# Last product of two chains in row form, in the node pass of a two-layer GNN kernel

## The diff under test

The last product of each chain is made with the activations as the stationary operand and the weight as the moving one, so that it comes out in rows, into bank 4 (chain d) and bank 7 (chain c). Its bias is put down first by a product of three rows of ones with three bf16 parts of the bias. Gate and relu then work on rows without a bias of their own, the two `back` functions with m = 2 are dropped, and the residual of chain d is added in rows, in two additions.

```diff
-            xT = [ring(f"n_xT{m}_", 4 if 0 < m < 3 else 2) for m in range(4)]
+            xT = [ring(f"n_xT{m}_", 4 if m else 2) for m in range(3)]
             sg = [ring(f"n_sg{m}_", 2) for m in range(3)]
-            zT = [ring(f"n_zT{m}_", 2) for m in range(4)]
+            zT = [ring(f"n_zT{m}_", 2) for m in range(3)]
+            zg = ring("n_zg", 2)
...
+                    def last_product(bank, of, w, bias, ready, left, made):
+                        def fn(g):
+                            p = parts(g)
+                            pe.wait_ge(ready, g.count())
+                            after(pe, left, g)
+                            T.matmul(bank[:, :, :], lhsT=ones3[:, :], rhs=bias, start=True, stop=False, skip_group_check=True)
+                            for k in range(U):
+                                last = T.matmul(bank[0:p, k, :], lhsT=of[g][:, k, 0:p], rhs=w, start=False, stop=True,
+                                                skip_group_check=True)
+                            last.then_inc(made, 1)
+                        return fn
...
-                    unrolled(pe, GT, [(LAG_P[m], product(m)) for m in range(3)]
-                             + [(LAG_B[m], back(m)) for m in range(3)]
+                    d_last = last_product(banks[4], xT[2], gat_w[:, 2, :], brow3[2][:, :, :], d_ad[1], d_sg[2], d_mm[2])
+                    c_last = last_product(banks[7], zT[2], wn[2][:, 0, :], brow7[2][0:3, :, :], c_re[1], c_re[2], c_mm[2])
+                    unrolled(pe, GT, [(LAG_P[0], product(0)), (LAG_P[1], product(1)), (LAG_P[2], d_last)]
+                             + [(LAG_B[m], back(m)) for m in range(2)]
                              + [(6, enter(banks[0], h, done1, d_c0, d_t0))]
-                             + [(LAG_ZP[m], zproduct(m)) for m in range(3)]
-                             + [(LAG_ZB[m], zback(m)) for m in range(3)]
+                             + [(LAG_ZP[0], zproduct(0)), (LAG_ZP[1], zproduct(1)), (LAG_ZP[2], c_last)]
+                             + [(LAG_ZB[m], zback(m)) for m in range(2)]
                              + [(22, enter(banks[1], zr, done2, c_c0, c_t0))], UN)
...
+                    def last_gate(g):
+                        p = parts(g)
+                        a.wait_ge(d_mm[2], g.count())
+                        after(a, d_rw[2], g, 2)
+                        S.activation(sg[2][g][0:p, :, :], banks[4][0:p, :, :], ACT.Sigmoid).then_inc(d_sg[2], 1)
+
+                    def last_relu(g):
+                        p = parts(g)
+                        a.wait_ge(c_mm[2], g.count())
+                        after(a, c_rw[2], g, 2)
+                        S.activation(zg[g][0:p, :, :], banks[7][0:p, :, :], ACT.Relu).then_inc(c_re[2], 1)
...
+                    def add_rows(g):
+                        p = parts(g)
+                        v.wait_ge(d_rw[1], g.count())
+                        after(v, done2, g, UN)
+                        V.tensor_tensor(group_of(of_macro(mid, g), g), ro[1][g][0:p, :, :], group_of(of_macro(xm, g), g),
+                                        ALU.add).then_inc(d_ad[2], 1)
+
+                    def add_gate(g):
+                        p = parts(g)
+                        v.wait_ge(d_ad[2], g.count())
+                        v.wait_ge(d_sg[2], g.count())
+                        V.tensor_tensor(group_of(of_macro(mid, g), g), group_of(of_macro(mid, g), g), sg[2][g][0:p, :, :],
+                                        ALU.add).then_inc(d_rw[2], 1)
...
-                                V.tensor_tensor(ro[4][g][0:p, :, :], banks[5 + m][0:p, :, :],
+                                V.tensor_tensor(ro[4][g][0:p, :, :], zg[g][0:p, :, :],
                                                 group_of(of_macro(mid, g), g), ALU.add).then_inc(c_rw[m], 1)
...
-                    unrolled(v, GT, [(LAG_P[m] + 1, add(m)) for m in range(3)]
+                    unrolled(v, GT, [(LAG_P[0] + 1, add(0)), (LAG_P[1] + 1, add(1)), (LAG_P[2] + 1, add_rows)]
                              + [(1, newton), (0, stats(0, xm, x_ld))]
-                             + [(LAG_B[0], rows_of(0)), (1, newton), (LAG_B[1], rows_of(1)), (LAG_B[2], rows_of(2))]
+                             + [(LAG_B[0], rows_of(0)), (1, newton), (LAG_B[1], rows_of(1)), (LAG_B[2], add_gate)]
```

More of the change, by code:

```diff
@@ L770, in fn @@
                             a.wait_ge(c_mm[m], g.count())
-                            if m < 2:
-                                after(a, c_mm[m + 1], g, 2)
+                            after(a, c_mm[m + 1], g, 2)
                             after(a, c_tr[m], g, 2)
@@ L776, in relu @@
                         return fn
-                    unrolled(a, GT, [(LAG_P[m], gate(m)) for m in range(3)]
+                    unrolled(a, GT, [(LAG_P[0], gate(0)), (LAG_P[1], gate(1)), (LAG_P[2], last_gate)]
                              + [(6, enter(banks[0], xT[0], d_t0, d_c0, d_ad[0], 2)),
                                 (5, apply(0, done1, xm, h, h_st, d_t0))]
-                             + [(LAG_ZP[m], relu(m)) for m in range(3)]
+                             + [(LAG_ZP[0], relu(0)), (LAG_ZP[1], relu(1)), (LAG_ZP[2], last_relu)]
                              + [(22, enter(banks[1], zT[0], c_t0, c_c0, c_mm[0], 2)),
@@ L857, in fn @@
                             v.wait_ge(d_sg[m], g.count())
-                            after(v, d_tr[m], g, 4 if m < 2 else 2)
+                            after(v, d_tr[m], g, 4)
                             V.tensor_tensor(xT[m + 1][g][:, :, 0:p], xT[m][g][:, :, 0:p], sg[m][g][:, :, 0:p],
@@ L870, in fn @@
                             v.wait_ge(d_tr[m], g.count())
[L871 to L877, removed]
-                        return fn
+                            stored(g, r_st[m])
+                            V.tensor_copy(ro[m][g][0:p, :, :], banks[5 + m][0:p, :, :]).then_inc(d_rw[m], 1)
+                        return fn
+                    def add_rows(g):
[10 more added lines that the diff above has]
+                                        ALU.add).then_inc(d_rw[2], 1)
                     def zrows_of(m):
@@ L882, in fn @@
                             p = parts(g)
-                            v.wait_ge(c_tr[m], g.count())
+                            v.wait_ge(c_tr[m] if m < 2 else c_re[2], g.count())
                             stored(g, r_st[2 + m])
```

## The program it belongs to

```python
h = jnp.maximum(_layernorm(x), 0.0)
x = x + gat(h)       # three times: h = h + sigmoid(gat_conv(h, Ws[m]) + bias[m])
h = jnp.maximum(_layernorm(x), 0.0)
x = x + gnn(h)       # three times: h = relu(concat([h, agg]) @ Wn[m] + bn[m])
```

## The kernel as it stood

| what | before |
|---|---|
| time, median of 3 | 6165.44 us |
| profiled execution: time, span | 6162.37 us, 6160.6 us |
| busy share PE / DVE / ACT / POOL, whole span | 81% / 71% / 56% / 69% |
| busy in 0 to 1000 us: PE / DVE / ACT / POOL | 911.39 / 869.60 / 806.22 / 744.17 us |
| granted TensorE clock in 0 to 1000 us, 1000 to 1800 us | 1.00, 0.99 |
| last product of chain d (L694) starts | 1763.0 us |
| GpSimd's last store of look-ups (L670) starts | 1870.5 us |
| VectorE's last addition (L888) starts | 1882.6 us |

### Profiler output for the unedited kernel

How to read it: one execution, slowest core, us unless ns; L and a number is a source line. 1 busy time by engine, 2 the same in 40 slices (tenths; PEclk the granted TensorE clock), 3 DMA queues, 4 the chain that set the end, 5 groups by cost and what they waited for, 6 DMA issues and landing times. The chain is left out here.

```text
span 6160.6 us, 105530 instructions
## 1 busy us (share of the span) xinstructions
PE 4995.6 (81%) x23702; PEld 2996.7 (49%) x23702; DVE 4399.5 (71%) x11923; ACT 3473.3 (56%) x7591; POOL 4257.2 (69%) x4317
## 2 busy tenths in 40 slices
PE   4999999999984678847783777799999997776675
PEld 2666666666651244424442444466656663333332
DVE  7888888888865799858885999666545544444443
ACT  4888888888865866636662566533323323333332
POOL 4777777777875337657756775377677757777777
PEclk9999999999997988868886888899999999999998
DMA  6888888888766657646764888677677765444442
GB/s 200 278 286 290 287 287 290 285 249 244 224 183 198 216 179 208 194 126 204 204 197 140 255 265 257 205 220 223 208 222 237 235 201 141 132 126 130 126 127 88
DMA packets 873056, 1288.61 MB, mean 209 GB/s; under 512 B 290838, under 2 KB 343799, under 8 KB 866139
## 3 DMA queue, kind: packets, MB, share of 16 engines
q1 hardware_dynamic: 729954, 1051.71, 51.2%
q0 software_dynamic: 142688, 232.29, 16.6%
HBM read 634.34 MB, written 654.88 MB: 209 GB/s over the span
## 5 line engine op out<-in xcount | busy, mean ns | idle before, releaser
L1771 POOL DMA_INDIRECT n_xs<-table,n_gi x1176 | 1213.2, 1032 | 569.5 <-issue 342.9
L1477 POOL DMA_INDIRECT g_xs<-table,g_gi x1048 | 1071.9, 1023 | 685.2 <-issue 305.8
L1914 DVE TENSOR_TENSOR_SCAN n_dT<-n_km,n_dT,bank 128x512 f32<-128x512 uint8 x291 | 372.3, 1279 | 1004.8 <-PE bank L1799 997.0
L1874 ACT ACTIVATE n_eT<-bank,edge_b 128x512 f32<-128x512 f32 x294 | 202.1, 687 | 807.8 <-PE bank L1816 807.8
L694 PE MATMUL bank<-n_xT,gat_w 128*128 128x512 f32 (+1 forms) x1176 | 543.4, 598 | 15.7 <-ACT n_xT L755 13.4
L713 PE MATMUL bank<-n_zT,wn 128*128 128x512 f32 (+1 forms) x1176 | 537.1, 592 | 6.6 <-ACT n_zT L755 6.6
L1782 POOL DMA_INDIRECT out_dram<-n_xn,n_eo x392 | 423.0, 1079 | 124.4 <-issue 114.9
L634 POOL DMA_INDIRECT node_map<-p_es x392 | 411.0, 1049 | 119.6 <-issue 116.8
L662 POOL DMA_INDIRECT p_lk<-node_map,p_gi x392 | 393.2, 1003 | 123.7 <-issue 109.4
L629 POOL DMA_INDIRECT p_rows<-in_x_dram,p_es x392 | 389.6, 994 | 124.7 <-issue 113.2
L1590 ACT ACTIVATE g_xw<-g_xs,g_cols 128x128 f32<-128x128 f32 x1176 | 371.0, 387 | 87.4 <-DVE g_cols L1279 52.3
(11 more groups left out here) (274 smaller groups left out, 12212.1 us busy)
## 6 DMA issues: line engine op xcount, KB each, us to landing
table<-n_ro SPq DMA_DIRECT2D x768, 256.0 KB
g_gb<-decays SPq DMA_DIRECT2D x294, 256.0 KB
n_xd<-table SPq DMA_DIRECT2D x294, 256.0 KB
table<-g_xn SPq DMA_DIRECT2D x196, 256.0 KB
g_xo<-table SPq DMA_DIRECT2D x196, 256.0 KB
edge_feats<-n_eT SPq DMA_DIRECT2D x196, 256.0 KB
table<-n_xn SPq DMA_DIRECT2D x196, 256.0 KB
n_ea<-edge_feats SPq DMA_DIRECT2D x196, 256.0 KB
```

The costliest lines, as they stand in the source:

```text
L1477: q.indirect_dma_start(out=xs[g % XR][:, u, :], out_offset=None, in_=tables[l], in_offset=bass.IndirectOffsetOnAxis(ap=gi[(g - G0) % 6][:, ...
L1771: q.indirect_dma_start(out=xs[g][:, u, :], out_offset=None, in_=tables[L], in_offset=bass.IndirectOffsetOnAxis(ap=gi[g][:, u, slot_word:sl ...
L1914: V.tensor_tensor_scan(in_order(dT[g][:, :]), kept(g), in_order(flat_banks[1]), 0.0 if begins(g) else carry(dT[g.before(1)]), ALU.mult, AL ...
```

## A guess before measuring

TensorE bounded the node pass before; the new wait's loop through ScalarE, TensorE and VectorE was to take 37.5 us for four steps against 34.6, +140 us over 49 fours, so 6290 us, range 6170 to 6340 us.

## On the chip

The kernel now needs 4.2% more time.

| what | before | after |
|---|---|---|
| time, median | 6165.7 us (8 runs) | 6430.58 us (8 runs, 6424.25 to 6440.72) |
| ratio, 95% interval | | 1.0424 [1.041, 1.0438] |
| profiled execution: span | 6160.6 us | 6427.2 us |
| products of chain d in columns start, first and last (three a group before, two after) | 78.9, 1763.0 us | 78.9, 2012.3 us |
| VectorE's last addition of the node pass starts | 1882.6 us | 2144.9 us |

The kernel is 264.9 us slower, and the node pass alone ends 262.3 us later (2144.9 against 1882.6), so the loss lies there. The pass was TensorE's before; now no engine is full. The windows of 200 to 1800 us of both kernels, before first; columns: stretch, its length, busy us and instructions of each engine, granted clock, DMA share, GB/s.

The account below looks back on a forecast made before the run.

Parts of the forecast that it names:

- TensorE sets the node pass at 8.65 us a step: Node pass: TensorE runs without gaps, 12 matmul records and 32 transposes per one-group step, 8.65 us, over 196 groups.
- the row form is worth nothing on TensorE: Last products on TensorE: bias and row product 1.32 us, against 1.30 us for product and four transposes before.
- the wait closes a loop through ScalarE, TensorE and VectorE: Node pass: last gate needs its buffer from add_gate in the same step, closing a loop over two steps.
- The size: Node pass loop: two rounds make 37.5 us for four steps against 34.6, +140 us over 49 such fours.
- The norm scales: VectorE, one step in four: about 3 us more; third copy to add_gate 9.25 us instead of 6.2.
- The kernel before was put at 34.6 us for four steps: Node pass before the change: 34.6 us for four steps, the base against which the loop's 37.5 us was set.
- slack which wasn't seen: Node pass: unseen slack may take some of the +140 us; no size given.
- The way to the other side: Node pass: buffer slack swallows the wait, row form under 1.30 us, GpSimd holds; about 6153 us; no separate chance given.

## Looking back

### Why the prediction was right in direction and wrong in size

The main cause is one buffer wait. In the changed kernel ScalarE's last gate has two buffers, and the one that it needs is freed by an addition which VectorE makes ninth in the same step; ScalarE waited for it 537.6 us in all, in 194 of its 196 gates. With a third buffer, and nothing else altered, the kernel took 6193.07 us in place of 6430.58; with that wait alone put into the old kernel, and no row form, it took 6388.63 us in place of 6163.04.

- That TensorE sets the node pass at 8.65 us a step, and that a longer step would show in full: right, but for one step in four of 9.1 us. The whole loss of 264.9 us lies in the pass, whose last VectorE addition came 262.3 us later.
- That the row form is worth nothing on TensorE (1.32 against 1.30 us): nearly right. Bias and row product took 1.31 us, but the products ahead of a bias product took 0.09 us more, so a plain step without the wait was 8.87 us, and the kernel with three buffers 0.52% slower than before (interval 0.35% to 0.69%). There was no gain for the wait to eat. With the two bias products left out as well a plain step took 7.84 us, so each of them cost 0.52 us with its neighbours, not 0.32.
- That the wait closes a loop through ScalarE, TensorE and VectorE, longer than TensorE's work: right, and shown by undoing it in three ways. A third buffer gave 6193 us; add_gate moved to the front of VectorE's step 6216 us; ScalarE's enter and apply (2.0 us) moved out of the loop 6246 us, 44 us above the third buffer when each is set against its own kernel before, where some 50 had been worked out beforehand.
- The size, 37.5 us for four steps against 34.6 and so +140 us: this is the step that failed. Four steps took 40.83 us against 35.1. The loop was taken to close over two steps, by way of the second chain's back transposes, in 3.2 us (gate to TensorE's first product) + 7.8 us (to VectorE's third copy) + 6.2 us (to add_gate and the next gate) = 17.2 us, and 20.25 us where the norm scales fall in it. That way exists, but its legs were put too short: they measured 3.28 + 8.27 + 6.45 = 18.00 us, and 21.05 us with the norm scales. There is also a way round within one step that was not seen, by the first chain's back transposes: gate, enter, apply and relu 3.28 us, TensorE 3.20 us, transposes and hand-over 0.63 us, two copies and add_gate 1.98 us, 9.09 us in all against 9.00 us a step. It sets the plain steps, yet adds only 0.2 us to four. The short legs are 1.6 us of every four steps, the unseen way 0.2 us.
- The norm scales, 3.05 us once in four steps: right. From VectorE's third copy to the gate it was 9.50 us with them and 6.45 us without; between TensorE's first products it shows as 2.84 us.
- The clock had no term at all. TensorE's pause of 2.8 us behind the norm scales left it with a mean granted clock of 0.70 in the 5.7 us after, between its levels of 1.2 and 2.4 GHz, and the same work took 5.66 us in place of 4.07: another 1.59 us for four steps. With it the sum closes: 21.05 + 2 x 9.09 + 1.59 = 40.82 us, against 40.83 measured.
- The kernel before was put at 34.6 us for four steps and took 35.1, which made the forecast loss 0.5 us too large and hid a part of the miss. Over the pass, ScalarE's copy that brings a group into the chain stands 20.2 us later than before when the second chain begins (180.4 us against 160.2), 258 us later after another 42 fours, 5.7 us each, and 264 us later at its last group (2096.8 us against 1832.6). The first 20 us, lost while only one chain runs (there a step took 6.98 us in place of 5.28), had no term either.
- That slack which wasn't seen might take some of the 140 us: it took none, and the loss came out above the sum.
- The way to the other side, where the wait is swallowed and GpSimd holds the pass at about 6153 us: the ceiling is real, but not where it was put. Without the wait and without the bias products TensorE's chains were done by 1780 us, and GpSimd ran alone until 1957 us; that kernel took 6228.53 us. GpSimd's own chain had ended at 1870 us before the change.

### What to carry to other kernels

For every ring of buffers that a software pipeline uses across engines, write down in which step, and at which place of that step's list, the freeing operation stands; if it stands late in the same step as the operation that waits, a loop closes, and its length is to be compared with the bottleneck's step before anything is built. Price every way round, and take the one with the most time per step; here a way within one step (9.09 us) and one over two (9.00 us a step) lay side by side. Put in each leg the hand-over between engines and what the change itself moves into it: legs that were 0.8 us short on one round of two steps made up nearly half of what was missing for four steps. Where such a loop makes TensorE pause for microseconds, price the slower clock after the pause too; and where another engine's independent work ends within 1% of the stage, time taken off the bottleneck brings nothing.

### What the runs showed of the hardware

- The clock: a pause of TensorE of 2.8 us was followed by 5.7 us at a mean granted clock of 0.70, and one of 2.97 us by 4.4 us at 0.61, while a pause of 0.80 us once in four steps left the clock at 1.00 over 1600 us.
- A bias product of three rows and 512 columns in bf16 took 0.31 to 0.32 us to the start of the next product, and the float32 product ahead of it 0.09 us longer than elsewhere; a float32 product of 128 columns in row form took 1.00 / 4 = 0.25 us behind a bias product and 0.89 / 4 = 0.22 us without one, where a quarter of one of 512 columns takes 0.86 / 4 = 0.215 us.
- GpSimd slowed with the row form, and again where the steps were shortest. Its look-ups took 1017 ns in the kernel before, 1040 ns in row form with three buffers, and 1104 ns in row form without the bias, where steps were the shortest (32.5 us for four), and its last store moved from 1870.5 to 1902.0 and 1956.6 us. Pace alone does not order all the times: with long steps the last store came at 1864.8 us in columns (only the gate's wait moved) and at 1901.0 us in row form (the changed kernel), so the row form moved it by 31 to 36 us at either pace; from four steps of 40.8 to 35.7 us in row form it moved by 1 us, and to 32.5 us by another 54.6. The row form changes VectorE's reads: five of its additions per group now read both inputs from SBUF (two in columns, the two into the residual, the one of the output), where three did. The Trainium skill, GPSIMD Engine Reference, "1. Specifications", says that GpSimd shares its SBUF interfaces with VectorE and contends with VectorE instructions that have two SBUF inputs; the 31 to 36 us agree with that rule. No run altered those reads alone, and with shorter steps both they and the DMA traffic come closer together, so what makes the further 54.6 us stays open.
